# Both halves of eight weight chunks made inside the tile loop, and a ring of eight end one-hots made in pairs

### Which function is being tuned?

```python
e_ho = jax.nn.relu(feat[E_HH + E_OO:] @ W_ho + b_ho)      # 7424 of the 8192 edges
logit = (e_f @ W_a + b_a)[:, 0]
m = jax.lax.stop_gradient(jax.ops.segment_max(logit, edge_dst, num_segments=N))
ex = jnp.exp(logit - m[edge_dst])
alpha = ex / segment_sum(ex, edge_dst)[edge_dst]
z_f = segment_sum(alpha[:, None] * n_f[edge_src], edge_dst)
nf2 = jnp.concatenate([n_f, z_f], axis=1)
h_new = jax.nn.relu(nf2[:NH] @ W_hn + b_hn)
o_new = jax.nn.relu(nf2[NH:] @ W_on + b_on)
```

### Which lines change?

The number of slots for end one-hots grows from four to eight; GpSimd makes them for two tiles at once, with a subtract and a comparison with zero, in place of four comparisons. All eight chunks that TensorE uses during the softmax get both halves in the loop, one after every four pairs; the last four have places of their own outside the rings (`apart`), their low halves in place of the raw weights. Low halves of later chunks are made by VectorE alone. The maximum over the static logits is reduced ahead of the loop.

```diff
-U = 4
+U = 8
...
         def by_pool(n):
-            if n < END["hoB"]:
-                return False
-            if n < UX:
-                return True
-            return n % 4 == 3 and n < END["upd"]
+            return END["hoB"] <= n < UX
...
+        def apart(n):
+            return END["hoB"] + NB <= n < UX
...
+        def halves(n):
+            if apart(n):
+                return hi_apart[n - END["hoB"] - NB], lo_in_raw[:, n // 2 % NS, n % 2, :]
+            return W_hi[:, ring(n), :], W_lo[:, ring(n), :]
...
                 if n >= NS:
                     last_of = 2 * (n - NS) + 1
-                    if not split(last_of):
+                    if not split(last_of) or apart(last_of):
                         sp.wait_ge(chunk_used, last_of + 1)
...
             def ends(t):
                 if t >= U:
-                    pool.wait_ge(scattered, 1 + JO + t - U + 1)
-                ga.tensor_scalar(sc_r[:, t % U, :], irow[:, 1:Q + 1], keys[:, t, 0:1], None, ALU.is_equal)
-                ga.tensor_scalar(sc_l[:, t % U, 1, :], irow[:, 1:Q + 1], keys[:, t, 1:2], None, ALU.is_equal) \
-                  .then_inc(ends_made, 1)
+                    pool.wait_ge(scattered, 1 + JO + t + 2 - U)
+                pair = sc[:, t % U:t % U + 2, 0:2, :]
+                link(ga.tensor_tensor(pair, irow[:, 1:Q + 1].unsqueeze(1).unsqueeze(1).broadcast_to([P, 2, 2, Q]),
+                                      keys[:, t:t + 2, 0:2].unsqueeze(3).broadcast_to([P, 2, 2, Q]), ALU.subtract))
+                ga.tensor_scalar(pair, pair, 0.0, None, ALU.is_equal).then_inc(ends_made, 1)
...
-            for t in range(NT):
+            for t in range(0, NT, 2):
                 ends(t)
-                if t % 12 == 8 and t // 12 < NB:
-                    lows(END["hoB"] + t // 12, END["hoB"] + t // 12 + 1)
+                if t % 8 == 0 and 8 <= t <= 64:
+                    lows(END["hoB"] + t // 8 - 1, END["hoB"] + t // 8)
...
-            lows(END["hoB"] + NB, len(chunks))
...
-                if j % 6 == 3 and j // 6 < NB:
-                    high(END["hoB"] + j // 6)
+                if j % 4 == 2 and END["hoB"] + j // 4 < UX:
+                    high(END["hoB"] + j // 4)
...
-            highs(END["hoB"], END["hoB"] + NB)
             act.wait_ge(pick_made, 1)
             sa.copy(pick[:], pick_f[:])
             act.wait_ge(biases_in, 112)
             sa.copy(bn_parts[:], bn_rows).then_inc(act_step, 1)
+            high(UX)
+            high(UX + 1)
...
-            highs(END["hoB"] + NB, UX)
+            high(UX + 2)
+            high(UX + 3)
...
-            link(v.tensor_tensor(top_static[:], S_log[:, 0, :, :], S_log[:, 1, :, :], ALU.max))
+            top = soft.rearrange("p (h n) -> p h n", h=2)
+            link(v.tensor_tensor(top, S_log[:, 0, :, :], S_log[:, 1, :, :], ALU.max))
+            link(v.tensor_reduce(small[:, 44:46], top, AX, ALU.max))
...
-            link(v.tensor_tensor(top_static[:], top_static[:], S_log[:, 2, :, :], ALU.max))
-            link(v.tensor_reduce(small[:, 2:4], top_static[:], AX, ALU.max))
+            link(v.tensor_reduce(small[:, 2:4], S_log[:, 2, :, :], AX, ALU.max))
+            link(v.tensor_tensor(small[:, 2:4], small[:, 2:4], small[:, 44:46], ALU.max))
```

More of the change, by code:

```diff
@@ L57, in gnn_two_layers @@
         xT_lo = sb("xT_lo", [P, KC, N], F32R)
-        W_raw = sb("W_raw", [P, NS, 2, D])
+        before_lows = ExitStack()
+        W_raw = sb("W_raw", [P, NS, 2, D], F32, before_lows)
+        before_lows.close()
+        lo_in_raw = sb("lo_in_raw", [P, NS, 2, D], F32R)
         W_hi = sb("W_hi", [P, NB, D], F32R)
@@ L61, in gnn_two_layers @@
         wa_bc = sb("wa_bc", [P, D])
-        bias_bc = sb("bias_bc", [P, 3, D])
+        bias_bc = sb("bias_bc", [P, 2, D])
+        before_hi = ExitStack()
+        b_ho_bc = sb("b_ho_bc", [P, D], F32, before_hi)
+        before_hi.close()
+        hi_3 = sb("hi_3", [P, D], F32R)
         ident = sb("ident", [P, P])
@@ L78, in gnn_two_layers @@
         rest = sb("rest", [P, 1 + JO])
+        before_oh = ExitStack()
+        tile_oh = sb("tile_oh", [P, JS, NT], BF16, before_oh)
+        before_oh.close()
         oh_dist = sb("oh_dist", [P, 2, 2, 2 * P], BF16)
         oh = sb("oh", [P, 2, 2, 2 * P], F32R)
-        sc_l = sb("sc_l", [P, U, 2, Q])
-        sc_r = sb("sc_r", [P, U, Q])
+        before_ends = ExitStack()
+        cum = sb("cum", [P, NC, JH], F32, before_ends)
+        before_ends.close()
+        sc = sb("sc", [P, U, 3, Q])
         junk = sb("junk", [P, D], BF16)
@@ L119, in gnn_two_layers @@
         x_both = sb("x_both", [P, KC, 2, 2, Q], F32R, regions)
-        st_oh = sb("st_oh", [P, 2, 1 + JO, N], BF16, regions)
-        st_scr = sb("st_scr", [P, 2, 3, N], BF16, regions)
+        before_hi_01 = ExitStack()
+        st_oh = sb("st_oh", [P, 2, 1 + JO, N], BF16, before_hi_01)
+        st_scr = sb("st_scr", [P, 2, 3, N], BF16, before_hi_01)
         sort = ExitStack()
@@ L134, in gnn_two_layers @@
         pos_oh = sb("pos_oh", [P, P, JS], BF16, sort)
-        tile_oh = sb("tile_oh", [P, JS, NT], BF16, sort)
         tcls = sb("tcls", [P, 1, NT], F32, sort)
@@ L142, in gnn_two_layers @@
         gate = sb("gate", [P, NC, JH], BF16, ranks)
-        cum = sb("cum", [P, NC, JH], F32, ranks)
         ranks.close()
@@ L146, in gnn_two_layers @@
         sort.close()
+        before_hi_01.close()
+        hi_01 = sb("hi_01", [P, 2, D], F32R, regions)
+        behind_hi_01 = sb("behind_hi_01", [P, 2 * P], F32, regions)
         key_rows = sb("key_rows", [P, 2, NT * P], U8, regions)
-        top_static = sb("top_static", [P, 2, N], F32, regions)
+        hi_2 = sb("hi_2", [P, D], F32R, regions)
         regions.close()
@@ L165, in gnn_two_layers @@
         last.close()
-        bn_rows = y1[0:Q]
+        bn_rows = y2[0:Q]
+        hi_apart = [hi_01[:, 0, :], hi_01[:, 1, :], hi_2[:], hi_3[:]]
         soft = junk[:].bitcast(F32)
@@ L246, in by_pool, with in_ring @@
         def by_pool(n):
-            if n < END["hoB"]:
-                return False
-            if n < UX:
-                return True
-            return n % 4 == 3 and n < END["upd"]
+            return END["hoB"] <= n < UX
         def split(n):
             return chunks[n][0] != "hh"
+        def apart(n):
+            return END["hoB"] + NB <= n < UX
         def hi_count(n):
             return sum(split(m) for m in range(n + 1))
+        def in_ring(n):
+            return [m for m in range(n + 1) if split(m) and not apart(m)]
         def ring(n):
-            return (hi_count(n) - 1) % NB
-        def before_in_ring(n):
-            return [m for m in range(n + 1) if split(m)][-1 - NB]
+            return (len(in_ring(n)) - 1) % NB
+        def halves(n):
+            if apart(n):
+                return hi_apart[n - END["hoB"] - NB], lo_in_raw[:, n // 2 % NS, n % 2, :]
+            return W_hi[:, ring(n), :], W_lo[:, ring(n), :]
         def lo_count(n, pool):
@@ L320, in _ @@
                     sp.dma_start(ba_bc[:], b_a.partition_broadcast(P)).then_inc(consts_in, 16)
-                    for k, b in ((0, b_hh), (2, b_ho)):
-                        sp.dma_start(bias_bc[:, k, :], b.partition_broadcast(P)).then_inc(biases_in, 16)
+                    for to, b in ((bias_bc[:, 0, :], b_hh), (b_ho_bc[:], b_ho)):
+                        sp.dma_start(to, b.partition_broadcast(P)).then_inc(biases_in, 16)
             sp.wait_ge(dve_step, dve_at("out0"))
@@ L371, in lows @@
                         pool.wait_ge(hi_made, hi_count(n))
-                        ga.tensor_tensor(W_lo[:, ring(n), :], W_raw[:, n // 2 % NS, n % 2, :],
-                                         W_hi[:, ring(n), :].bitcast(F32), ALU.subtract).then_inc(lo_pool, 1)
+                        hi, lo = halves(n)
+                        ga.tensor_tensor(lo, W_raw[:, n // 2 % NS, n % 2, :], hi.bitcast(F32), ALU.subtract) \
+                          .then_inc(lo_pool, 1)
             def fetch_sources(t):
@@ L442, in high @@
                 act.wait_ge(w_in[n // 2 % NS], 16 * (n // 2 // NS + 1))
-                if n >= NB:
-                    act.wait_ge(chunk_used, before_in_ring(n) + 1)
-                sa.copy(W_hi[:, ring(n), :], W_raw[:, n // 2 % NS, n % 2, :]).then_inc(hi_made, 1)
+                if len(in_ring(n)) > NB and not apart(n):
+                    act.wait_ge(chunk_used, in_ring(n)[-1 - NB] + 1)
+                sa.copy(halves(n)[0], W_raw[:, n // 2 % NS, n % 2, :]).then_inc(hi_made, 1)
             def highs(a, b):
@@ L557, in scale_ends @@
             def scale_ends(t):
-                act.wait_ge(ends_made, t + 1)
+                act.wait_ge(ends_made, t // 2 + 1)
                 act.wait_ge(reduced, t + 1)
-                sa.activation(sc_l[:, t % U, 0, :], sc_l[:, t % U, 1, :], ACT.Copy, scale=keys[:, t, 2:3]) \
+                sa.activation(sc[:, t % U, 2, :], sc[:, t % U, 1, :], ACT.Copy, scale=keys[:, t, 2:3]) \
                   .then_inc(scaled, 1)
@@ L585, in _ @@
```

(23 more changed lines are left out.)

### What did one profiled run look like?

The page is one execution under the profiler, slowest core; times in us unless marked ns, Lnnn a source line. Parts: engine busy times, 40 slices in busy tenths (PEclk is TensorE's granted clock), DMA queues, the critical chain, the costliest instruction groups (busy, mean ns, idle before and its releaser), DMA issues.

```text
span 371.7 us, 4709 instructions
## 1 busy us (share of the span) xinstructions
PE 327.9 (88%) x1440; PEld 252.5 (68%) x1440; DVE 293.2 (79%) x411; ACT 195.8 (53%) x300; POOL 134.6 (36%) x203
## 2 busy tenths in 40 slices
PE   2999999999999997999999999872989998699580
PEld 1778877676646885888888888741777875588230
DVE  0799999949699786999999999797765667746535
ACT  3755495211044336977877775525156577343145
POOL 4300070281005400699898777472004331050000
PEclk9999999999999998999999999988699999699786
DMA  7998699799989990001101100142443996000002
GB/s 230 408 407 316 220 321 316 252 289 258 363 291 335 383 402 4 0 2 71 45 0 48 69 2 2 56 131 94 167 174 145 328 327 218 0 2 0 1 0 113
DMA packets 17640, 63.11 MB, mean 170 GB/s; under 512 B 2235, under 2 KB 2237, under 8 KB 17361
## 3 DMA queue, kind: packets, MB, share of 16 engines
q1 hardware_dynamic: 13520, 50.07, 36.9%
q0 software_dynamic: 2096, 8.74, 8.0%
q10 hardware_dynamic: 2000, 4.00, 3.0%
HBM read 59.64 MB, written 3.16 MB: 169 GB/s over the span
## 4 chain that ended last, share of the span: by engine, by line
PE 69%; DVE 21%; ACT 4%; issue 2%; DMA 2%; POOL 1%; SPq 0%; DVEq 0%; ACTq 0%
PE ps L1288 21%; PE ps L1135 10%; PE ps L1179 7%; PE ps L1384 7%; PE ps L1322 5%; DVE W_lo L707 4%; PE ps L1330 4%; PE ps L1295 3%; PE ps L1154 3%; PE ps L1354 3%; DMA x_nat<-in_x_dram 2%; PE ps L1410 2%; ACT W_hi L445 1%; DVE tile_val L728 1%; PE ps L1211 1%
## 5 line engine op out<-in xcount | busy, mean ns | idle before, releaser
L445 ACT CAST W_hi<-W_raw 128x1024 fp32r<-128x1024 f32 x72 | 73.2, 1046 | 63.1 <-DMA W_raw<-in_L_gnn_W_ho_dram 24.6
L943 DVE SCALAR_TENSOR_TENSOR ps<-ps,wa_bc 128x1024 f32<-128x1024 f32 x74 | 87.6, 1257 | 2.9 <-PE ps L1288 2.7
L707 DVE TENSOR_TENSOR W_lo<-W_raw,W_hi 128x1024 fp32r<-128x1024 f32 x58 | 70.7, 1243 | 21.2 <-ACT W_hi L445 18.2
L1288 PE MATMUL ps<-A_tab,oh 128*128 x148 | 53.7, 444 | 2.2 <-ACT oh L554 2.2
L372 POOL TENSOR_TENSOR W_lo<-W_raw,W_hi 128x1024 fp32r<-128x1024 f32 x14 | 35.4, 2538 | 48.3 <-ACT W_hi L445 48.3
L398 POOL TENSOR_SCALAR sc_r<-irow,keys 128x64 f32<-128x64 f32 x74 | 35.1, 474 | 39.9 <-PE ps L1295 39.8
L1288 PE MATMUL ps<-B_tab,oh 128*128 x148 | 47.0, 399 | 0.0
L1135 PE MATMUL ps<-W_hi,xT_hi 128*128 128x512 f32 x112 | 46.4, 414 | 0.6 <-DVE W_lo L707 0.6
L1135 PE MATMUL ps<-W_lo,xT_hi 128*128 128x512 f32 x112 | 44.2, 395 | 0.0
L560 ACT ACTIVATE sc_l<-sc_l,keys 128x64 f32<-128x64 f32 x74 | 24.5, 341 | 20.9 <-DVE ps L943 14.5
L1135 PE MATMUL ps<-W_hi,xT_lo 128*128 128x512 f32 x112 | 35.0, 394 | 0.0
(11 more groups left out here) (242 smaller groups left out, 548.1 us busy)
## 6 DMA issues: line engine op xcount, KB each, us to landing
W_raw<-in_L_gnn_W_oo_dram SPq DMA_DIRECT2D x8, 1024.0 KB, 9.8
W_raw<-in_L_gnn_W_ho_dram SPq DMA_DIRECT2D x8, 1024.0 KB, 5.2
W_raw<-in_L_gnn_W_hh_dram SPq DMA_DIRECT2D x8, 1024.0 KB, 8.6
W_raw<-in_L_gnn_W_hn_dram SPq DMA_DIRECT2D x8, 1024.0 KB, 5.0
W_raw<-in_L_gnn_W_on_dram SPq DMA_DIRECT2D x8, 1024.0 KB, 5.0
W_raw<-in_L_gnn_W_dram SPq DMA_DIRECT2D x4, 1024.0 KB, 4.9
key_rows<-key_rows_scratch POOLq DMA_DIRECT2D x1, 2304.0 KB, 14.3
table_scratch<-tabs ACTq DMA_DIRECT2D x2, 1024.0 KB, 6.6
```

What stands on the lines that cost most here:

```text
L445: sa.copy(W_hi[:, ring(n), :], W_raw[:, n // 2 % NS, n % 2, :]).then_inc(hi_made, 1)
L707: v.tensor_tensor(W_lo[:, ring(n), :], W_raw[:, n // 2 % NS, n % 2, :], W_hi[:, ring(n), :].bitcast(F32), ALU.subtract).then_inc(lo_made, 1)
L943: v.scalar_tensor_tensor(acc, acc, 0.0, wa_bc[:], ALU.max, ALU.mult, accum_out=keys[:, t, 2:3]).then_inc(reduced, 1)
L1288: ins = mm(acc[:, n * 512:(n + 1) * 512], oh[:, t // 2 % 2, k, t % 2 * P:(t % 2 + 1) * P], tab[:].rearrange("p q d -> p (q d)")[:, n * 512 ...
```

### How fast was the old version?

| | |
|---|---|
| median of 3 runs | 372.44 us (372.4 to 373.7) |
| profiled execution | 373.84 us, span 371.7 us |
| busy over the span | PE 327.9 us (88%), DVE 293.2 (79%), ACT 195.8 (53%), POOL 134.6 (36%) |
| 160 to 220 us (loop), busy per 20 us | PE 20.0, DVE 20.0, ACT 16.7, 16.0 and 15.0, POOL 17.9, 16.9 and 16.3; granted clock 1.00 |
| 237.5 to 259.2 us (softmax) | PE 12.34 of 21.70, DVE 19.94, ACT 11.63, POOL 12.37; granted clock 0.87 |
| first product for z (16 matmuls, L1354) | 6.64 us; the second, of the same size, 3.72 us |
| 270.9 to 302.6 us (rest of the update) | PE 31.68 of 31.70; granted clock 1.00 |

### What happened to the run time?

The edit saved 2.4% of the run time.

The changed kernel takes 363.01 us (362.84 to 364.0, 4 runs) against 372.42 us before (372.28 to 373.7, 4 runs): ratio 0.9757, 95% interval 0.9719 to 0.9795. That is 9.4 us less by the medians, inside the predicted range and on the predicted side.

What follows compares the result with a forecast made beforehand. VectorE was taken to bound the kernel: gapless reductions in the loop, then the softmax chain. 372.4 us less 7.9 from the softmax plus 1 for the loop gave 365.5, 8 times in 10 between 361.5 and 369.5.

Steps and rivals of the forecast that it cites:

- the low halves delay the softmax: Softmax behind the loop: VectorE operations run long beside GpSimd's low halves; moving these and the maximum gives back 7.9 us.
- Which low halves they are: Softmax: GpSimd's four low halves of 2.4 us and more, moved into the loop, were taken as what slows VectorE.
- its last 1.9 us: End of the softmax: the last scaling over 128x256 falls from 2.32 to 0.4 us, another 1.9 us back.
- The loop's price: Loop: eight low halves instead of four and paired operations put GpSimd behind by up to 0.8 us a round; counted 1 us.
- the rival by which a pair costs 2.4 us: Loop: wide GpSimd operations make it grow about 15 us, kernel 380 us; slower by over 0.5% got 0.08.
- The ring of eight as what pays for GpSimd's lag: Loop: eight slots for end one-hots absorb some 4 us of GpSimd's falling behind the reductions.
- TensorE's clock: First z product: half clock expected to stay after some 4 us idle; if it went, up to 2.9 us more back.

### Why was the prediction right, and where its terms were off?

The main cause is that VectorE no longer stands still behind GpSimd during the softmax. The stretch from the loop's end to the transposes of the softmax fell from 22.9 to 14.7 us. Four VectorE operations, which had taken 2.35, 2.48, 2.75 and 2.32 us, took 0.71, 0.44, 0.76 and 0.36, which is 7.6 us of it, and the maximum made ahead of the loop is the other 0.5. Runs show it both ways. With four GpSimd subtractions put back beside the softmax of the changed kernel, on data that nobody reads, that stretch took 20.0 us, 5.3 more, and the kernel 370.0, ratio 0.9933 to the kernel before in place of 0.9757. With no GpSimd low half beside the softmax of the kernel before (four left out, the later ones given to VectorE), its ring and loop untouched, that stretch took 15.2 us and the ratio was 0.977. That TensorE has its weights early is not the cause: in the run with the subtractions it had them too, and the stretch grew by the 5.3 us all the same.

- That the low halves delay the softmax and cost 7.9 us there with the maximum: right, measured 8.1. The size was well estimated because the rows held an operation of the same shape, 0.70 us, with GpSimd quiet; the comparison, priced at that, takes only 0.44.
- Which low halves they are: the prediction spoke of four that move into the loop. They cost 5.7 us of stalls. The last scaling was held by a fifth, of a chunk used later, which the change hands to VectorE. With the four alone left out of it the kernel before took 365.8 us and the two scalings still 2.70 us instead of 0.74. With every fourth late low half back on GpSimd the changed kernel took 366.6 us. The sum was right, the owner of its last 1.9 us wrong.
- The loop's price, counted as 1 us: mis-sized, it is 0 (the loop ended at 236.37 and 236.38 us). The subtract and the comparison over 256 elements took 0.62 and 0.85 us, 1.47 a pair, and not 1.8 to 1.95. Four pairs and a low half are 8.3 us where the reductions give 9.4, and not 9.6 to 10.3 (its own figures add up to 10.2). So GpSimd never fell behind, and the rival by which a pair costs 2.4 us and the kernel takes 380 had no ground.
- The ring of eight as what pays for GpSimd's lag: not needed. With four slots and single comparisons, and all eight low halves in the loop, the kernel took 364.2 us, ratio 0.9766, and VectorE waited 0.4 us between 150 and 230 us.
- TensorE's clock: the prediction let the first z product stay at half clock, 2.9 us at stake. It stayed for the first part only: the granted clock was 0.50 (1.2 of 2.4 GHz) from 251 to 253 us, after 3.6 us without a matmul, and 0.66 on average over the product, which took 5.55 us. In the kernel before TensorE had paused 6.5 us, the granted clock was 0.50 and then 0.55, and the product took 6.62 us. Half of this gain of 1.1 us was lost again: VectorE had taken on a fourth low half behind the softmax and came to the z product's low part 0.5 us after ScalarE had the high one. That new wait was not foreseen.
- The measured 9.4 us against the predicted 6.9: 1 us is the loop's price that did not come, 0.2 the softmax. The rest is in no term of the prediction. In the two profiles 0.6 more comes back by the start of the second z product, 0.7 in the first twelve matmuls of the second layer (5.25 to 4.55 us, granted clock 0.54 and 0.64), and 0.4 in its weighted sums (6.22 to 5.79 us, 0.59 and 0.63), with the same instructions. The runs that share the undisturbed softmax do not all have it: with four slots, and with no low half beside the softmax, the second z product took 5.41 us instead of 3.72. Runs of one kernel differ as much: of 13 further runs of the kernel before, the two at a mean granted clock of 0.964 took 370.2 and 370.4 us and the six at 0.951 took 373.3 to 374.0, while three of the changed kernel's four, at 0.963, took 362.8 to 363.1. Those are only 7.4 us apart. So 1 to 2 us of the gain depend on where TensorE's half clock falls. What decides that was not tried, nor whether the change has a part in it.

The stall has a rule in the Trainium skill, SBUF — State Buffer, section "Who interferes with whom": VectorE and GpSimd share a pair of SBUF ports as an exclusive lock, taken by VectorE operations in a two-port mode, or with two SBUF inputs while GpSimd reads SBUF, and the one that comes second waits for the whole instruction. The traces agree. The product and the sum have two SBUF inputs, the comparison and the scaling one; all began after a GpSimd low half, which reads SBUF, and ended 0.2 to 0.6 us after it had ended. That the last two ran in a two-port mode stands in no row; the comparison's 0.44 us against the product's 0.71 for the same shape would fit it. The loop's reductions, one input in PSUM and one in SBUF, kept 1256 ns beside eight low halves.

### What carries over to other kernels?

When a short VectorE chain between SBUF tiles lies on the path, look at every GpSimd instruction that overlaps it, one by one: each one that held an operation here cost 1.2 to 2.1 us of its 2.3 to 2.8, and the tell is an operation that takes several times what the same shape takes elsewhere and ends just behind a GpSimd end. Move such work beside VectorE operations that read PSUM, where here it cost nothing, and check who owns each stall before crediting a part of a change. Slack that is added to carry the moved work (a deeper ring, paired operations) should be tried without, since here the loop held without it.

### What did the runs show of the hardware?

- On GpSimd a comparison over 128x64 took 0.44 us and one over 128x256, four times the size, 0.85. A subtraction of two inputs with repeated elements over 128x256 took 0.62, less than the comparison of one input with a constant; one over 128x1024 took 2.40.
- The reciprocal over 128x512 took 3.35 us with GpSimd busy or idle, while the clamp of the same shape in front of it took 0.43 alone and 2.48 when it began 0.2 us after a GpSimd subtraction.
- A waiting VectorE operation got in between two GpSimd instructions in a row: of four none held it for two lengths, and GpSimd's own instruction showed 2.81 us instead of 2.40 where VectorE had gone first.
- The half clock that followed TensorE's idle time fell on the first z product alone (6.62 us, then 3.72; granted clock 0.55 and 1.00) or on parts of both (5.12 and 5.41; 0.72 and 0.69) in kernels with the same matmuls there. In the four profiles where TensorE paused 1.2 to 1.7 us before the second z product it took 3.72 us, in the three where it paused 2.0 to 2.2 us 5.41; that the pause decides it is not shown.
